# A graph network kernel: VectorE's rectification and the row stores of the edge network, each one chunk later in the order

**Trace summary.** How to read it: one execution, slowest core, us unless ns; L and a number is a source line. 1 busy time by engine, 2 the same in 40 slices (tenths; PEclk the granted TensorE clock), 3 DMA queues, 4 the chain that set the end, 5 groups by cost and what they waited for, 6 DMA issues and landing times.

```text
span 1128.6 us, 52918 instructions
## 1 busy us (share of the span) xinstructions
PE 982.1 (87%) x19806; PEld 877.0 (78%) x19807; DVE 994.7 (88%) x1682; ACT 823.1 (73%) x1385; POOL 577.3 (51%) x614
## 2 busy tenths in 40 slices
PE   2788888877699999999999983799999999999992
PEld 1556655667599999999999982698999999999981
DVE  8788888865799999999999982799999999999995
ACT  0577677710698888888888864498888888888861
POOL 0000000000477777777777760477777777777760
PEclk9999999988899999999999995799999999999995
DMA  2233333320343333333333321233333333333320
GB/s 72 64 98 96 90 98 98 97 81 25 95 101 84 80 91 87 80 80 95 82 80 88 89 39 42 72 88 83 90 88 80 80 86 92 80 80 87 89 40 12
DMA packets 83877, 89.73 MB, mean 80 GB/s; under 512 B 17976, under 2 KB 68320, under 8 KB 83808
## 3 DMA queue, kind: packets, MB, share of 16 engines
q1 hardware_dynamic: 64160, 83.72, 25.4%
q0 software_dynamic: 19520, 5.04, 6.2%
q10 hardware_dynamic: 128, 0.03, 0.0%
HBM read 73.71 MB, written 14.60 MB: 78 GB/s over the span
## 4 chain that ended last, share of the span: by engine, by line
PE 71%; DVE 10%; issue 8%; ACT 3%; SPq 3%; POOL 2%; DVEq 2%; DMA 2%; ACTq 0%; POOLq 0%
PE psum L1232 42%; PE psum L1250 7%; PE psum L1199 4%; PE psum L1266 4%; PE psum L1161 3%; SPq L324 3%; PE psum L1220 2%; DVE rings L764 2%; POOL arena L472 2%; PE psum L1280 2%; PE psum L1289 1%; PE psum L1255 1%; PE psum L1270 1%; PE psum L1149 1%; ACT arena L555 1%
## 5 line engine op out<-in xcount | busy, mean ns | idle before, releaser
L472 POOL DMA_INDIRECT arena<-table_dram,gidx x610 | 577.1, 946 | 520.0 <-DMA table_dram<-rings 334.7
L1232 PE MATMUL psum<-fresh,arena 128*128 128x208 bf16 (+1 forms) x6012 | 539.9, 250 | 9.6 <-ACT arena L565 3.3
L1232 PEld LDWEIGHTS psum<-fresh,arena 128*128 128x128 bf16 x6012 | 512.7, 98 | 25.9 <-issue 12.0
L821 DVE TENSOR_TENSOR arena<-psum,arena 128x416 f32<-128x416 f32 (+1 forms) x544 | 269.7, 550 | 22.7 <-PE psum L1232 19.6
L826 DVE TENSOR_REDUCE arena<-arena 128x128 f32<-128x1664 f32 (+1 forms) x116 | 234.8, 2025 | 4.0
L851 DVE TENSOR_TENSOR arena<-arena,psum 128x1344 f32<-128x1344 f32 x116 | 179.2, 1544 | 18.3 <-ACT psum L529 7.5
L511 ACT ACTIVATE arena<-psum 128x416 f32 x271 | 122.5, 542 | 46.4 <-PE psum L1199 46.2
L555 ACT ACTIVATE arena<-arena,keys 128x1024 f16<-128x1024 f16 (+1 forms) x116 | 139.8, 1205 | 16.2 <-DMA arena<-keys_dram 10.8
L559 ACT ACTIVATE arena<-arena,ones 128x1024 bf16<-128x1024 f16 (+1 forms) x116 | 141.2, 1217 | 12.3
L565 ACT ACTIVATE arena<-arena,ones 128x1024 bf16<-128x1024 f16 (+1 forms) x116 | 140.5, 1211 | 0.2
L560 ACT ACTIVATE arena<-arena,keys 128x1024 f16<-128x1024 f16 (+1 forms) x116 | 139.3, 1201 | 0.0
(11 more groups left out here) (175 smaller groups left out, 844.8 us busy)
## 6 DMA issues: line engine op xcount, KB each, us to landing
arena<-hidden_dram SPq DMA_DIRECT2D x116, 224.0 KB
arena<-keys_dram SPq DMA_DIRECT2D x86, 288.0 KB
hidden_dram<-fresh SPq DMA_DIRECT2D x68, 192.0 KB, 2.3
arena<-table_dram,gidx POOLq DMA_INDIRECT x610
arena<-keys_dram SPq DMA_DIRECT2D x30, 256.0 KB
edges_sb<-in_edge_t SPq DMA_DIRECT2D x68, 78.0 KB
table_dram<-rings SPq DMA_DIRECT2D x4, 200.0 KB, 1.9
turned<-arena SPq DMA_DIRECT2D x46, 8.0 KB, 1.7
```

What stands on the lines that cost most here:

```text
L472: pool.indirect_dma_start(out=xsrc[c % 4][:, j, :], out_offset=None, in_=rows[ph], in_offset=bass.IndirectOffsetOnAxis(ap=gidx[:, t:t + 1] ...
L821: nc.vector.tensor_tensor(picked[:, j:j + m, :, :], pick_bank[j // 2][:, 0:m * LOWS * FEAT].rearrange("p (j b f) -> p j f b", j=m, f=FEAT) ...
L1232: last = mm(pick_bank[j // 2][:, at:at + (t1 - t0) * FEAT], key_hot[s][:, a * EC + j * P:a * EC + (j + 1) * P], parts[:, k, t0:t1, :], sta ...
```

**Starting point.**

| what | value |
|---|---|
| time, median of 3 runs | 1128.49 us (1127.79 to 1129.83) |
| profiled execution, its own time | 1130.46 us |
| its span | 1128.6 us |
| PE busy | 982.1 us (87%) |
| DVE (VectorE) busy | 994.7 us (88%) |
| ACT (ScalarE) busy | 823.1 us (73%) |
| POOL (GpSimd) busy | 577.3 us (51%) |
| first and last rectification on VectorE | 37.6 and 228.2 us, 34 of them |

**Task.**

```python
x = _layernorm(x + gcn(x, edge_index, W1, b1, W2, b2))       # 16 features
# second block, edgefeats is 103125 x 13, HID = 32, NC = 16
w = relu(edgefeats @ fnet_w1 + fnet_b1) @ fnet_w2 + fnet_b2  # the edge network
W = w.reshape(-1, nc, nc)
for _ in range(2):
    m = einsum('ei,eio->eo', hx[edge_src], W)
    agg = segment_sum(m, edge_dst) * inv_deg[:, None]
    hx = gru_cell(agg, hx)
x = _layernorm(x + hx)
```

**Change tried.** VectorE rectifies the even chunk c - 2 after the one-hots of the even chunk c, where it rectified the even chunk c - 1 after the one-hots of the odd chunk c. SyncE stores chunk c - 2 after it has issued the load of chunk c, where it stored chunk c - 1. The last rectification and the last two stores follow behind the loops. ScalarE's rectification of the odd chunks stays where it is, as does TensorE's order.

```diff
@@ SyncE
                 sp.dma_start(edges_sb[s][1:MLP_ROWS, :], edge_t[:, ds(c * (2 * P), 2 * P)]).then_inc(edges_in[s], 16)
-                if later(c, 1):
-                    store_hidden(c - 1, 1 - s, m + s - 1)
+                if later(c, 2):
+                    store_hidden(c - 2, s, m - 1)
 
             sp.wait_ge(flag_ready, 1)
             general = sp.value_load(flag_i[0:1, 0:1], min_val=0, max_val=1)
             steps_of_two(sp, edge_step)
-            store_hidden(ECHUNKS - 1, 1, ECHUNKS // 2)
+            for s in range(2):
+                store_hidden(ECHUNKS - 2 + s, s, ECHUNKS // 2)
@@ VectorE
             def edge_step(c, s, m):
                 make_hot(c, s, m)
-                if s == 1:
-                    relu_hidden(c - 1, 0, m)
+                if s == 0 and later(c, 2):
+                    relu_hidden(c - 2, 0, m - 1)
@@ VectorE
                         steps_of_two(dve, edge_step)
+                        relu_hidden(ECHUNKS - 2, 0, ECHUNKS // 2)
                         dve.wait_ge(adj_summed, SUBS - 1)
```

**Effect.** About level: a run takes 0.29% more time than it did.

The changed kernel takes 1131.76 us (median of 11 runs, 1129.84 to 1134.48) against 1128.49 us (11 runs): ratio 1.0029, 95% interval 1.0017 to 1.0041. It is 0.3% slower, where 1.1% faster was forecast. The profiled execution has a span of 1131.0 us (before 1128.6). VectorE's memset that closes the stage starts at 234.9 us in the trace after and at 230.8 us in the one before, so the loss lies in the stage that was changed. What follows it took 896.1 us after and 897.8 us before, which is why the spans differ by less than the stage's end; over all six kernels of this document it took 895.1 to 897.9 us.

The account below looks back on a forecast made before the run. The prediction took a loop through VectorE and TensorE, 5.79 us for two chunks, as the bound. Saving 0.3 to 0.45 us over 33 pairs, 10 to 15 us, gave 1116 us, 8 times in 10 between 1110 and 1125.

Parts of the forecast that it names:

- that TensorE's 0.74 us ahead of an even chunk is a wait for VectorE's one-hots: Adjacency loop, TensorE before even chunks: it waits 0.74 us for one-hots; a pair saves 0.3 to 0.45 us likely.
- That a loop through two engines bounds the stage: Adjacency loop: VectorE waits 0.64 us for TensorE's edge network, TensorE 0.74 us for one-hots; period 5.79 us for two chunks.
- That an even chunk, behind the loop's jump, costs about as much as an odd one or a little more: TensorE's issue before even chunks: about the odd chunk's 0.29 us or a little more, so a pair saves 0.45 us at most.
- That stores one chunk later have about a chunk of slack: Stores, and edge loads queued behind them, have about a chunk of slack; the stage's end needs neither.
- The way to a slower kernel that was named: In this stage TensorE loses full clock or an edge load comes late: 0.2 us a pair, about 1135 us; slower 0.05.

**Why the prediction was wrong.**

Nothing was saved because what held TensorE ahead of an even chunk was its own sequencer, not the one-hots: the gap there was 0.736 us before and is 0.733 us now. The kernel became 3.3 us slower because the store of the odd chunk's rows, now issued 0.34 us later, lies over a register load of TensorE, which takes 0.866 us in place of 0.738 us in each pair of chunks; with that store put back alone, the kernel took 1127.74 us, level with the kernel before.

**The step that failed: that TensorE's 0.74 us ahead of an even chunk is a wait for VectorE's one-hots, of which 0.3 to 0.45 us a pair can be saved, since ahead of an odd chunk, whose one-hots are ready, it stands for only 0.29 us.** The trace names the semaphore that came last as the releaser, and the one-hots did come last of what it counts. But they were not what held the matmul. Ahead of an even chunk TensorE's own sequencer was still at the loop's jump (about 0.5 us from its compare-and-branch to the table load) and then at the table load, the load of eight offsets into registers (0.59 us). From the end of that load to the first matmul it is 0.153 us at every even chunk of the kernel before, and 0.149 us at every odd one, where nothing was waited for; it is the same 0.153 us in the changed kernel, whose one-hots are ready 1.4 us ahead. Where one-hots did hold a matmul (in the kernel before with TensorE's loop of four chunks in place of two), it followed them by 0.057 us in eight chunks of ten; in the kernel before it followed by 0.28 us, so they had some 0.2 us to spare. With TensorE's loop of four chunks in the changed kernel the even chunks without a jump had a gap of 0.23 us and the kernel took 1118.77 us. That TensorE gains where the jump goes is shown, and also that VectorE's new order leaves room for it; in the kernel before, the same loop gave no clear gain (1126.01 us, ratio 0.9989, 0.9974 to 1.0004).

**That a loop through two engines bounds the stage.** VectorE's wait for the edge network did go, as said, all of it. But only half of the loop was real: VectorE waited for TensorE, while TensorE had its one-hots some 0.2 us before its sequencer came to them. The wait moved to the one-hot buffer (25.7 us in 32 waits).

**That an even chunk, behind the loop's jump, costs about as much as an odd one or a little more.** This condition was put in without a row for it. The gap behind the jump is 0.44 us longer than the one ahead of an odd chunk (0.73 against 0.29 us), which is the whole saving that had been counted; where the jump was taken out it fell by 0.5 us.

**That stores one chunk later have about a chunk of slack.** They have, as data; nothing waits for them. The harm came from where their transfer falls. It is the main cause of the loss: the odd chunk's store, issued 0.34 us later behind the even chunk's store and the edge load, runs its transfer over TensorE's table load ahead of the odd chunk. 33 x 0.128 = 4.2 us is what the longer load makes; the stage ends 4.1 us later, and the kernel's median is 3.3 us longer. Issuing that store 0.34 us earlier again, with VectorE's order kept, brought the load to 0.744 us and the kernel to 1127.74 us, level with the kernel before (ratio 0.9999, 0.9981 to 1.0016). Moving it away from the load, with VectorE's order kept, brought 0.591 us and 1122.92 us, 0.5% faster than before (0.9947, 0.9927 to 0.9967): in the kernel before, the store had already lain over the load in part. VectorE's comparison of one-hots, which lies over the longer load too, did not matter: ahead of even chunks it covers 0.586 of the load's 0.590 us.

**The way to a slower kernel that was named** (the clock falls, or an edge load comes too late) did not come about: the granted clock of the changed kernel is 1.00 from 60 to 220 us, and no wait for edges appears.

The Trainium skill, "DMA: Bandwidth & Descriptors", section "Latency and other measured facts", gives a `tensor_load` a floor of about 600 ns; TensorE's load of eight registers took 587 ns at least, close to that, but ScalarE's load of four took 0.31 us, so for four the figure is no floor here and the measurement decides. The Trainium skill, "SBUF — State Buffer", section "SBUF: two separate sides", says that engine accesses and DMA use separate ports and cannot slow each other. The register load of an engine's sequencer was slowed by a store's transfer here (0.59 to 0.87 us), and that page of the Trainium skill does not say on which side such a load goes. Here too the measurement decides.

**What to carry to other kernels.**

A wait that the profile puts down to a semaphore is only worth its length if the engine's own sequencer was done earlier; look at the jump, register and table-load records ahead of the instruction, and compare the end of the last of them with the start, at a place that waits and at one that doesn't. A loop with a register load at the head of each turn pays for both in every turn, on the engine that sets the pace; longer turns were worth more here (13 us, in the changed kernel) than the wait that was taken away, though no clear gain as long as VectorE's one-hots came just in time (1126.01 against 1127.79 us, with VectorE's old order). And a store that nobody waits for still has a place in time; when its order is changed, see what short access its transfer falls on, here a register load that TensorE waits for.

**What the hardware showed that was not expected.**

A register load's time depends on where a 192 KB store from SBUF lies against it. With no store over it, TensorE's load of eight offsets takes 0.587 to 0.597 us in the changed kernel (30 loads). In the kernel before, a transfer that began 0.35 us or more ahead of the load cost nothing (31 loads, 0.587 to 0.603 us); one that began 0.24 to 0.09 us ahead made it 0.676 to 0.820 us, and each of these 30 loads ended 0.16 to 0.18 us after the store's last packet. In the changed kernel one that began between 0.05 us ahead of the load and 0.26 us behind its start made it 0.837 to 0.928 us (29 loads). With TensorE's loop of four chunks there, one that began 0.31 to 0.40 us behind made it 0.836 to 0.888 us, one 0.43 to 0.46 us behind 0.706 to 0.777 us, and one 0.50 us or more behind cost nothing (0.588 to 0.593 us). The transfer the other way, a 78 KB load of edges into SBUF, cost nothing where it lay over the table load and the store was that far off (15 loads with 48 to 76 of its 78 packets, at most 0.593 us). The share of the DMA engines in the window of the load alone does not tell it: here two loads of the kernel before, then one of the changed kernel (window, its length and the busy time and number of TensorE's weight loads, clock, DMA share, GB/s).

```profile
202.14:202.73 0.59, 0.00 (x0) 1.00 0.34 100
204.77:205.46 0.69, 0.22 (x2) 1.00 0.99 249
```
```profile
196.28:197.18 0.90, 0.31 (x3) 1.00 0.70 220
```

A third of the engines' time cost the first load nothing, and the third load is longer at a lower share than the second. ScalarE's load of four offsets, next to TensorE's, goes with it in the changed kernel: 0.31 us without a store, 0.46 to 0.61 us under one. Why the transfer's position matters so, and what the two share, no run here shows.
